# Depthwise convolution: four PSUM places for the first group of band matrices, and ScalarE's piece of tile 1 one batch later

### What is the reference?

```python
xq = clip(floor(x / 2**-16) * 2**-16, -2**15, 2**15 - 1)
wq = sign(w) * exp2(clip(round(log2(abs(w) + 1e-45)), -14, 0))
out = conv_general_dilated(xq, wq, window_strides=(1, 1), padding=((1, 1), (1, 1)),
                           feature_group_count=C, dimension_numbers=('NCHW', 'OIHW', 'NCHW'))
```

### Which lines change?

In group 0 the batches go round `PLACES` = 1 + 2 * 3 * 512 / (4 * 256) = 4 places: `band_ps`, and three pieces of two banks each of `sums`, which no tile has used yet. TensorE waits for the copy of the batch four places earlier instead of the batch just before. ScalarE's piece of tile 1 stands behind batch 3 instead of batch 2. Later groups use `band_ps` alone, as before.

```diff
--- before.py
+++ after.py
@@ -31,6 +31,7 @@
 ONES = 2 * P + P
 XB, HB, LB, OB = 8, 4, 4, 5
 ON_DVE = 1984
+PLACES = 1 + 2 * CH * 512 // (PRODUCTS * 256)
 assert JOIN * GROUP <= 512 // (PRODUCTS // 2)
 
 
@@ -72,6 +73,15 @@
         wg = sb("wg", [BUILD_K, C], fp32)
         sums = ctx.enter_context(nc.psum_tensor("sums", [P, 2, CH, 512], fp32))
         band_ps = ctx.enter_context(nc.psum_tensor("band_ps", [P, PRODUCTS, 256], fp32))
+        sums_line = sums[:, :, :, :].rearrange("p h c n -> p (h c n)")
+
+        def band_place(group, i):
+
+            place = i % PLACES if group == 0 else 0
+            if place == 0:
+                return band_ps[:, :, :]
+            at = (place - 1) * PRODUCTS * 256
+            return sums_line[:, at:at + PRODUCTS * 256].rearrange("p (n m) -> p n m", m=256)
 
         x_in = [sem(f"x_in{i}") for i in range(XB)]
         w_in = sem("w_in")
@@ -145,7 +155,7 @@
                 act.wait_ge(band_sums, group * STEP + i + 1)
                 nc.scalar.activation(
                     bands[:, group % 2, :, i * BATCH:(i + 1) * BATCH].rearrange("p c (n j) -> p c n j", n=PRODUCTS),
-                    band_ps[:, :, 0:JOIN * GROUP].rearrange("p n (j c) -> p c n j", c=GROUP),
+                    band_place(group, i)[:, :, 0:JOIN * GROUP].rearrange("p n (j c) -> p c n j", c=GROUP),
                     ACT.Copy).then_inc(bands_ready, 1)
 
 
@@ -154,7 +164,7 @@
             shift(0)
             for i in range(STEP):
                 evict_bands(0, i)
-                if i == 2:
+                if i == 3:
                     shift(1)
             for t in range(TILES):
                 low_part(t)
@@ -259,13 +269,14 @@
         def _(pe):
             def build_bands(group, i):
 
-                if group > 0 or i > 0:
-
+                if group > 0:
                     pe.wait_ge(bands_ready, group * STEP + i)
+                elif i >= PLACES:
+                    pe.wait_ge(bands_ready, i - PLACES + 1)
                 for n in range(PRODUCTS):
                     at = BAND - JOIN - i * BATCH - n * JOIN
                     last = nc.tensor.matmul(
-                        band_ps[:, n, 0:JOIN * GROUP].rearrange("p (j c) -> p j c", c=GROUP),
+                        band_place(group, i)[:, n, 0:JOIN * GROUP].rearrange("p (j c) -> p j c", c=GROUP),
                         ones[:, at:at + P], wd[:, :, group * GROUP:(group + 1) * GROUP], start=True, stop=True)
                 last.then_inc(band_sums, 1)
```

### What did one profiled run look like?

How to read it: one execution, slowest core, us unless ns; L and a number is a source line. 1 busy time by engine, 2 the same in 40 slices (tenths; PEclk the granted TensorE clock), 3 DMA queues, 4 the chain that set the end, 5 groups by cost and what they waited for, 6 DMA issues and landing times.

```text
span 776.6 us, 9168 instructions
## 1 busy us (share of the span) xinstructions
PE 604.2 (78%) x3584; PEld 335.8 (43%) x3584; DVE 750.1 (97%) x548; ACT 719.4 (93%) x641; POOL 0.2 (0%) x4
## 2 busy tenths in 40 slices
PE   3685888787887887877878878878887788788776
PEld 1342444444444444444444444444444444444333
DVE  7799999999999999999999999999999999999992
ACT  4895999999999999999999999999999999999995
POOL 0000000000000000000000000000000000000000
PEclk9998999999999999999999999999999999999999
DMA  9998999999999999999999999999999999999976
GB/s 367 375 406 337 374 425 426 427 426 428 426 428 426 427 426 426 427 425 427 427 427 426 426 426 427 426 428 427 426 427 426 426 427 426 428 426 428 426 319 279
DMA packets 37158, 320.97 MB, mean 413 GB/s; under 512 B 4204, under 2 KB 4348, under 8 KB 4348
## 3 DMA queue, kind: packets, MB, share of 16 engines
q1 hardware_dynamic: 18516, 160.29, 49.4%
q10 hardware_dynamic: 18600, 160.10, 49.0%
HBM read 160.34 MB, written 160.04 MB: 413 GB/s over the span
## 4 chain that ended last, share of the span: by engine, by line
DMA 34%; ACT 32%; DVE 29%; PE 3%; issue 1%; DVEq 0%; ACTq 0%
DMA out_rows<-ob 33%; DVE xb L231 24%; ACT lo L126 23%; ACT xb L118 5%; DVE xb L215 3%; ACT ob L134 3%; PE sums L283 2%; ACT bands L146 1%; PE band_ps L267 1%; DMA ones<-ones_rows 1%; DVE hi L224 1%; DVEq L223 0%; DVE wd L207 0%; DVE lo L238 0%; ACTq L152 0%
## 5 line engine op out<-in xcount | busy, mean ns | idle before, releaser
L283 PE MATMUL sums<-hi,bands 128*128 128x407 f16 x1536 | 518.0, 337 | 151.7 <-DVE hi L224 98.1
L283 PE MATMUL sums<-lo,bands 128*128 128x407 f16 x1536 | 518.0, 337 | 0.0
L231 DVE SCALAR_TENSOR_TENSOR xb<-hi,xb 128x2444 f32<-128x2444 f16 x128 | 344.6, 2692 | 0.0
L134 ACT ACTIVATE ob<-sums 128x1221 f32<-128x1221 f32 x256 | 303.0, 1185 | 24.1 <-DMA out_rows<-ob 15.8
L126 ACT ACTIVATE lo<-xb 128x2444 f16<-128x2444 f32 x128 | 286.7, 2240 | 16.0 <-DVE xb L231 7.3
L283 PEld LDWEIGHTS sums<-hi,bands 128*128 128x128 f16 x1536 | 149.9, 98 | 294.6 <-DVE hi L224 122.3
L283 PEld LDWEIGHTS sums<-lo,bands 128*128 128x128 f16 x1536 | 149.7, 97 | 104.1 <-issue 1.5
L224 DVE TENSOR_SCALAR hi<-xb 128x2444 f16<-128x2444 f32 x128 | 182.0, 1422 | 6.5 <-ACT xb L118 5.0
L215 DVE TENSOR_SCALAR xb<-xb 128x1984 f32<-128x1984 f32 x128 | 151.1, 1180 | 0.7 <-DMA xb<-x_rows 0.7
L146 ACT ACTIVATE bands<-band_ps 128x768 f16<-128x768 f32 x128 | 103.2, 806 | 6.1 <-PE band_ps L267 6.1
L238 DVE TENSOR_SCALAR lo<-lo 128x2444 f16<-128x2444 f16 x128 | 100.5, 785 | 2.5 <-ACT lo L126 2.5
(11 more groups left out here) (8 smaller groups left out, 2.6 us busy)
## 6 DMA issues: line engine op xcount, KB each, us to landing
xb<-x_rows SPq DMA_DIRECT2D x128, 1222.0 KB, 18.6
out_rows<-ob ACTq DMA_DIRECT2D x128, 1221.0 KB, 18.4
w<-w_rows SPq DMA_DIRECT2D x1, 108.0 KB
ones<-ones_rows ACTq DMA_DIRECT2D x1, 54.0 KB
spread<-spread_rows ACTq DMA_DIRECT2D x1, 2.2 KB
```

The source lines that it names most:

```text
L134: nc.scalar.activation(ob[:, t % OB, :].rearrange("p (c n) -> p c n", c=CH)[:, :, h * HALF:(h + 1) * HALF], sums[:, h, :, 0:HALF], ACT.Cop ...
L231: nc.vector.scalar_tensor_tensor(x, hi[:, t % HB, :], -TO_HALF_GRID, x, ALU.add, ALU.subtract).then_inc(rest_ready, 1)
L283: last = nc.tensor.matmul(sums[:, h, c, 0:HALF], band, parts[k][:, first:first + HALF], start=(side == 0 and k == 0), stop=(side == 1 and ...
```

### How long did it take before?

| | |
|---|---|
| time, median of 3 | 777.81 us |
| the profiled execution: its time, its span | 778.43 us, 776.6 us |
| DVE busy (VectorE) | 750.1 us, 97% of the span |
| ACT busy (ScalarE) | 719.4 us, 93% |
| PE busy (TensorE) | 604.2 us, 78% |
| moved by DMA | 320.97 MB, mean 413 GB/s |
| band copies of ScalarE, L146 | 128, 806 ns each |

### What was predicted before the run?

The prediction took transfers to bound the kernel after the start (752 us at about 427 GB/s) and passed on VectorE's whole 4.55 us of idle time: 777.8 - 4.6 = 773.2 us, range 772.4 to 775.2.

### Did it help?

The edit saved 0.72% of the run time.

The changed kernel takes 772.81 us (median, 772.46 to 773.30), beside 777.95 us of the kernel before: 5.1 us less. The ratio of the times is put at 0.9928, with a 95% interval of 0.9916 to 0.9940, which is 5.6 us with an interval of 4.7 to 6.5 us; it is not the quotient of the two medians, which is 0.9934. The profiled execution has a span of 771.2 us (776.6 before), so the two traces differ by 5.4 us.

A forecast was written before the change was run, and what follows sets the result against it.

The forecast's parts named there:

- the copies would run 0.71 us apart: Group 0 at the start: with four places ScalarE copies batches back to back, about 0.71 us each instead of 1.72 us.
- TensorE's 0.84 us per batch: Group 0 at the start: if TensorE's batch time sets the pace instead, little changes; batches and piece end at worst at 15.1.
- ScalarE's lead at its first low part: Start of the kernel: ScalarE's first low part, at 20.90 before, starts some 6 us earlier.
- VectorE's 4.55 us of idle time: Ahead of VectorE's high part of tile 2: of the 6 us, only this idle time goes, as VectorE is busy until about 19.1.
- the move of the piece of tile 1: Group 0 at the start: ScalarE's piece of tile 1, near 11, still comes ahead of VectorE's need at 14.
- the strongest counter-argument: Later saturated stretch: stores wait behind earlier loads and the shift is absorbed, 777.8 us; chance of within 0.2% put at 0.04.
- The first hole: Transfers at 21 to 40 us, 374 GB/s, 2.4 us lost: earlier loads and stores fill it; if only this closes, 775.4 us.
- The larger backlog: Transfers after the first hole: a backlog about 1 to 2 us larger eats part of the second hole without closing it.
- the second hole: Transfers at 60 to 80 us, 335 GB/s, 4.3 us lost, where VectorE computes the other weights: partly eaten, not closed.
- further on the transfers are the limit: After the start: transfers bound the kernel, about 427 GB/s for 321 MB being 752 us; time in which they are not full counts.
- the shift of 4.6 us: From the second hole to the end: VectorE's whole 4.55 us shift stays, 777.8 - 4.6 = 773.2 us.
- the late, saturated stretch: Transfers after the second hole: the shift stays to the end, with no further gain or loss forecast there.

### Why was the prediction right in its mechanism and short in its size?

The main cause: at the start VectorE stood idle for 4.55 us, because ScalarE's piece of tile 2 came behind 8 band batches that TensorE and ScalarE made in turns. With more places the batches come from ScalarE back to back, VectorE no longer waits for ScalarE there, and the time falls from 777.95 to 772.81 us, by 5.1 us (5.6 us by the ratio, interval 4.7 to 6.5). That it is VectorE's idle time, and not the speed of the bands as such, is shown by these kernels, against the mean of 772.9 us of the three that leave no such idle time (the first low part is ScalarE's, of tile 0):

| kernel | first low part, from the landing of tile 0 | VectorE idle for ScalarE at the start | time | above 772.9 |
|---|---|---|---|---|
| the changed kernel | 6.8 us | 0 | 772.81 us | |
| four places, the piece of tile 1 not moved | 7.4 us | 0 | 772.85 us | |
| two places | 7.8 us | 0 | 773.06 us | |
| one place, the piece of tile 2 ahead of the first low part | 14.0 us | 3.12 us | 776.19 us | 3.3 us |
| four places, six batches copied two times | 12.2 us | 3.25 us | 776.16 us | 3.3 us |
| one place, the piece of tile 1 later | 13.8 us | 4.70 us | 777.80 us | 4.9 us |
| the kernel before | 13.5 us | 4.55 us | 777.95 us | 5.0 us |

The last column follows the third almost one for one, across two different waits (for the piece of tile 2, and for the low part of tile 0), and not the second: 14.0 us with 776.19 stands beside 13.5 us with 777.95. The match is no finer than the measurement: the intervals of the ratios are 0.7 to 1.1 us to either side, and the kernel before, measured beside the others three times, took 777.95, 778.02 and 778.38 us.

Point by point:

- That the copies would run 0.71 us apart, and the first low part start near 14.3 us, was right: about 0.7 us and 13.99 us. TensorE's 0.84 us per batch, named as what might set the pace instead, was too much: with places free it makes three batches between 7.60 and 9.52 us, 0.64 us each. The Trainium skill says in PSUM — Partial Sum Buffer, section "PSUM bank collisions raise a hardware error", that TensorE writing and ScalarE reading different banks run clean; the trace agrees as far as durations can show it: in group 0 the six copies from the pieces of `sums` take 0.84 us on average and the two from `band_ps` 0.82 us, while TensorE fills other places, and with one place a copy takes 0.81 us.
- That of ScalarE's lead at its first low part (forecast 6, measured 6.9 us) only VectorE's 4.55 us of idle time count was right. With six batches copied twice the first low part came 5.45 us later, and only 3.35 us of time were lost (4.1 us by the ratios).
- That the move of the piece of tile 1 neither helps nor hurts was right: 777.8 us with one place, and 772.85 us without the move with four.
- That the transfers would give the shift room was right, and the strongest counter-argument, a transfer limit that absorbs it, fell. The first hole, a stretch in which the transfers are not full, at 21 to 40 us, went from 374 to 417 GB/s. The larger backlog, forecast as 1 to 2 us, took 1.8 us of the second hole, behind the later weights, and left it open. Up to the same place in the work 37.0 MB were moved in 95.22 us instead of 37.3 MB in 100 us.
- The reason given for this, that further on the transfers are the limit, does not hold for most of the kernel. From 100 to 620 us the transfers are full at 427 GB/s, but VectorE is busy for 519.94 of 520 us in the kernel before and 520.00 in the changed one, and between 100 and 480 us no compute engine waits for a transfer. VectorE's own 5.76 us per tile set the pace, and that is why its lead is the same 4.78 us at tile 2 and 4.80 us at tile 100. Only behind tile 100 do ScalarE's waits for the slots of stores slow it.
- The step that missed is the last one, that the shift of 4.6 us stays unchanged to the end. The lead was 4.78 us in the traces up to tile 100, and 5.48 us at the end; in place of the forecast 4.6 us the medians give 5.1 and the ratio 5.6 us. The forecast time of 773.2 us was 0.4 us above the median; the ratio, applied to 777.95 us, gives 772.35 us, just under the forecast's lower bound of 772.4. The mis-sized term is the late, saturated stretch, which was put at zero and measured 0.7 us in this pair of executions. The rest of the 5.48 us is the forecast's 4.55, 0.14 us from the landing of tile 0 and 0.09 us of overlap between instructions.
- The 0.7 us are not shown to come from the change. They arise where ScalarE waits for stores: from 100 us on it waits 15.8 us in the kernel before and 14.1 us in the changed one. But with only the move, at an unchanged time, it waits 14.9 us, and with the piece of tile 2 brought forward and still one place 14.1 us. The lead over the kernel before's trace grows behind tile 100 by 0.4 us (0.35 to 0.74) in the first and 0.5 us (2.02 to 2.52) in the second. It grows by 0.4 us (5.21 to 5.63) with four places and the piece of tile 1 not moved, by 0.3 us (5.13 to 5.45) with two places, and by 0.6 us (1.91 to 2.51) with six batches copied twice. So 0.3 to 0.6 us of this growth stand in every other trace, also where the time is unchanged, which points to the one trace of the kernel before rather than to the change. By the ratios the three kernels without idle time gain 5.6, 5.1 and 5.0 us. What part of the 0.5 to 1.0 us beyond the forecast belongs to the change stays open; with an interval of about 0.9 us to either side the runs don't decide it.

### What carries over to other kernels?

When a stretch at the start runs ahead, look for the engine that carries the rest of the kernel, and count only the time in which that engine stands still; here 6.9 us on ScalarE were worth 4.55 us on VectorE. Two PSUM places were as good as four within the interval: ScalarE's first low part came 1.0 us later, and VectorE still did not wait. Full transfers are not by themselves a limit: here they were full for 500 us while VectorE, idle for less than 0.1 us, set the pace, and the early gain was passed on. So look for who waits before calling a stretch limited by its transfers, and compare the bytes moved up to the same place in the work, not at the same time. Whether the gain would also pass without the hole in the transfers behind the later weights was not tested.

### What did the runs show of the hardware?

- The 16 parts of one store drift apart while the transfers are full at 427 GB/s. In the kernel before the landing records of tile 12's store are 2.2 us apart from first to last, those of tile 80's store 8.9 us; in the changed kernel 2.6 and 7.3 us. An eviction waits for the last one, so the slot of a store comes free 23.7 us after its issue from tile 80 to tile 115 of the kernel before, and there the stores are issued 5.93 us apart instead of 5.76. The Trainium skill says in DMA: Bandwidth & Descriptors, section "Why a DMA increments its semaphore by 16 and not by 1", that the engines of one DMA finish independently and each counts the semaphore up when its own data has landed; the trace agrees, with those spreads. Why one engine falls behind is not shown.
- The start of the first tile's work moved by 0.6 us between executions (6.79 to 7.36 us over the seven traces), with nothing changed ahead of it. Spans of single traces have to be compared with that taken off.
